# Small weights fetched one phase earlier, and a bias added per chunk instead of once, in a two-layer network

**Profile.** One profiled execution on the slowest core, in us unless ns is written; L12 is line 12 of the kernel. 1 busy time (PEld: TensorE's weight loads), 2 busy tenths in 40 slices (PEclk: granted clock), 3 DMA queues, 4 the chain that ended last, 5 costly groups with the idle time before them and its releaser, 6 DMA issues. The chain is left out here.

```text
span 1514.4 us, 20651 instructions
## 1 busy us (share of the span) xinstructions
PE 1197.7 (79%) x5833; PEld 844.8 (56%) x5835; DVE 938.7 (62%) x1865; ACT 637.3 (42%) x1496; POOL 397.1 (26%) x354
## 2 busy tenths in 40 slices
PE   2647999988999997986749661602999999999993
PEld 1435777765777766875649550301555555555552
DVE  3676888867888864443513347440377787867774
ACT  1343333332333332322225522201577777777772
POOL 1342222201222211224565344634001112020202
PEclk9787999999999998995569875755599999999997
DMA  3000100100010102930346400335010111011000
GB/s 99 0 1 29 36 31 31 36 8 23 32 36 31 33 16 86 155 92 1 104 131 200 148 1 16 103 107 158 0 47 24 42 41 44 29 36 49 28 1 1
DMA packets 103603, 78.97 MB, mean 52 GB/s; under 512 B 24683, under 2 KB 93391, under 8 KB 103404
## 3 DMA queue, kind: packets, MB, share of 16 engines
q1 hardware_dynamic: 98444, 67.27, 17.1%
q0 software_dynamic: 5088, 10.83, 2.0%
HBM read 43.02 MB, written 23.17 MB: 44 GB/s over the span
## 5 line engine op out<-in xcount | busy, mean ns | idle before, releaser
L697 POOL TENSOR_TENSOR grad_h_hl<-grad_h,grad_h_hl 128x512 fp32r<-128x512 f32 x64 | 83.1, 1298 | 346.4 <-ACT grad_h_hl L676 346.4
L2310 PE MATMUL bank<-dyn_w,expert_hidden 128*128 x320 | 136.2, 509 | 0.0
L684 ACT CAST grad_r_hl<-bank 128x128 fp32r<-128x128 f32 x64 | 17.1, 267 | 220.7 <-PE bank L647 220.7
L2193 POOL DMA_INDIRECT out<-result,row_number x40 | 39.6, 990 | 195.3 <-DVE result L2440 186.2
L2426 DVE TENSOR_SCALAR softplus<-ctrl_b 128x1152 f32<-128x1152 f32 (+1 forms) x40 | 28.6, 714 | 78.6 <-ACT ctrl_b L2394 78.6
L639 PEld LDWEIGHTS bank<-grad_hT,theta_proj 128*128 128x128 f32 x512 | 67.3, 192 | 6.6 <-ACT grad_hT L679 1.2
L639 PE MATMUL bank<-grad_hT,theta_proj 128*128 128x128 f32 x512 | 68.1, 276 | 0.0
L1484 ACT ACTIVATE moe_hT<-bank,b_by_feature 128x128 f32<-128x128 f32 x156 | 44.6, 369 | 54.6 <-PE bank L1452 54.6
L706 DVE SCALAR_TENSOR_TENSOR grad_s<-grad_sig,bank 128x512 f32<-128x512 f32 x64 | 44.0, 688 | 36.5 <-ACT grad_sig L670 36.5
L620 PE MATMUL bank<-grad_dval,grad_k 128*128 128x512 f32 x128 | 65.4, 592 | 0.0
L622 PE MATMUL bank<-grad_dgate,grad_k 128*128 128x512 f32 x128 | 65.3, 592 | 0.0
(11 more groups left out here) (485 smaller groups left out, 3432.7 us busy)
## 6 DMA issues: line engine op xcount, KB each, us to landing
tile_w<-expert_w_rows SPq DMA_DIRECT2D x80, 128.0 KB, 2.4
tile_w1T<-w1T_rows SPq DMA_DIRECT2D x39, 256.0 KB
grad_kT<-kT SPq DMA_DIRECT2D x66, 128.0 KB, 2.0
token_rows_sorted<-zeros SPq DMA_DIRECT2D x1, 5440.0 KB, 52.2
grad_k<-ktok SPq DMA_DIRECT2D x64, 64.0 KB, 1.8
w_natural<-L_ffn_w SPq DMA_DIRECT2D x16, 256.0 KB, 5.9
token_rows<-token_rows_sorted SPq DMA_DIRECT2D x10, 288.0 KB, 5.4
sorted_in<-zeros SPq DMA_DIRECT2D x1, 2574.0 KB, 32.8
```

Source lines behind the costliest of these rows:

```text
L697: nc.gpsimd.tensor_tensor(hp[a][:, 1, :], h[a][:, :], hp[a][:, 0, :], ALU.subtract).then_inc(m["h_low"], 1)
L2193: pool.indirect_dma_start(out=rows, out_offset=bass.IndirectOffsetOnAxis(ap=ids[:, c * CT + t:c * CT + t + 1], axis=0), in_=xx[u][:, t * P ...
L2310: last = nc.tensor.matmul(cb[:, c0:CTRL], hp[u][:, s, cols], g.w2flat[:, at], start=False, stop=True)
```

**Timings so far.**

| what | value |
|---|---|
| median of 3 runs | 1516.82 us (1513.59 to 1521.18) |
| the profiled execution's own time | 1516.17 us |
| its span | 1514.4 us |
| TensorE busy | 1197.7 us (79%) |
| VectorE busy | 938.7 us (62%) |
| ScalarE busy | 637.3 us (42%) |
| GpSimd busy | 397.1 us (26%) |
| mean granted TensorE clock | 0.867 |
| routing: a VectorE multiply of 128x256 (L159, at 980.63 us) | 0.43 us |
| dynamics: one GpSimd subtraction of a chunk (128x512, L2206) | from 1139.85 us, 1.27 us long |
| dynamics: the next VectorE instruction that begins after it (L2426) | at 1142.97 us, after 1.83 us idle |

**Computes.**

```python
# layer 0, attention: projections, then two steps of training at test time
qkv = x @ qkv_w + qkv_b                      # q, k, v of 128 features each
q = q / (norm(q) + 1e-6) * qn_scale + qn_bias     # per head, 16 heads of 8
k = k / (norm(k) + 1e-6) * kn_scale + kn_bias
theta = {'gate': ttt_gate, 'val': ttt_val, 'proj': ttt_proj}
for _ in range(2):
    theta = {n: muon_update(theta[n], grads[n]) for n in theta}
# layer 0, feed-forward: one of eight experts for each token
# layer 1, attention over the sequences, per head (diagonal scores)
scores = sum((xr @ Wq.T) * (xr @ Wk.T)) / sqrt(128)
attn = softmax(scores, axis=sequences) * sum_over_tokens(xr @ Wv.T)
# layer 1, feed-forward: two of eight experts, two steps of dynamics, refinement
logits = gelu(xf @ router_w1 + router_b1) @ router_w2 + router_b2
integrated, v = two_steps(xf, top2(softmax(logits)), sigmoid(shared_weight))
refined = gelu(integrated @ refine_w1 + refine_b1) @ refine_w2 + refine_b2
out = xf + integration_weight * refined
```

**Patch.** The loads of the projection phase's small weights are issued in the very first phase, behind those of the input and the constants. Those of Wq, Wk and Wv are issued near the end of the experts' phase; Wk and Wv are repeated for the heads by the DMA, not by VectorE. Those of the router are issued in the diagonal attention. The tiles that they fill are allocated further out. The refinement's bias is no longer added to all tiles in the routing; GpSimd adds it to each chunk of residual rows after they are read back in the dynamics, behind the chunk's subtraction of `mu` in the second step, and VectorE's last sum waits for that.

```diff
 # load_phase
             sp.dma_start(k.const[:, :], d["const"]).then_inc(loaded, 16)
+            sp.dma_start(k.qkv_w[:, :], d["L0_attn_qkv_w"]).then_inc(k.qkv_loaded, 16)
+            sp.dma_start(k.qk_bias[:, :], spread(d["L0_attn_qkv_b"][0:2 * P])).then_inc(k.qkv_loaded, 16)
...
+            sp.dma_start(k.k_scale_bias[:, 1, :], spread(d["L0_attn_kn_bias"])).then_inc(k.qkv_loaded, 16)
+            sp.dma_start(k.theta_gate[:, :], d["L0_attn_ttt_gate"]).then_inc(k.theta_loaded, 16)
...
 # qkv_phase
-                sp.dma_start(w[:, :], d["L0_attn_qkv_w"]).then_inc(loaded, 16)
...
                 wait(sp, theta_loaded, 48)
 # experts_phase, behind the last load of an expert's weights
+                sp.dma_start(k.wq[:, :], d["L1_attn_Wq"]).then_inc(da_loaded, 16)
+                for to, of in ((k.wk_repeated, d["L1_attn_Wk"]), (k.wv_repeated, d["L1_attn_Wv"])):
+                    sp.dma_start(to[:, :, :], of.unsqueeze(1).to_broadcast([HD, HEADS, HD])).then_inc(da_loaded, 16)
                 for a in range(OUTS):
                     sp.wait_ge(stored[a], 16 * len(range(a, PADDED, OUTS)))
+                sp.wait_ge(da_loaded, 48)
 # diagonal_attention_phase
-                sp.dma_start(wq[:, :], d["L1_attn_Wq"]).then_inc(loaded, 16)
-                sp.dma_start(wk[:, :], d["L1_attn_Wk"]).then_inc(loaded, 16)
-                sp.dma_start(wv[:, :], d["L1_attn_Wv"]).then_inc(loaded, 16)
+                for to, of in ((g.router_w1[:, :], d["L1_ffn_router_w1"]),
...
+                               (g.shared_weight[:, 0:1], spread(d["L1_ffn_shared_weight"]))):
+                    sp.dma_start(to, of).then_inc(router_loaded, 16)
+                sp.wait_ge(router_loaded, 80)
...
             def _(pe):
-                pe.wait_ge(loaded, 48)
-                pe.wait_ge(repeated, 2)
...
             def _(dve):
-                dve.wait_ge(loaded, 48)
-                for to, of in ((wkr, wk), (wvr, wv)):
-                    nc.vector.tensor_copy(to[:, :, :], of[:, :].unsqueeze(1).to_broadcast([HD, HEADS, HD])
-                                          ).then_inc(repeated, 1)
 # route_phase (sync; the waits for these loads of PE, ACT and DVE go too)
-                sp.dma_start(w1[:, :], d["L1_ffn_router_w1"]).then_inc(loaded, 16)
...
-                sp.dma_start(sw[:, 0:1], spread(d["L1_ffn_shared_weight"])).then_inc(loaded, 16)
 # route_phase (gpsimd)
-                pool.wait_ge(xr_ready, CHUNKS)
-                xs = g.stage[:, :, P + META:ROW]
-                c.link(nc.gpsimd.tensor_tensor(xs, xs, g.rb2[:, :].unsqueeze(1).to_broadcast([P, TILES, P]), ALU.add))
 # dynamics_phase (gpsimd, in each step)
                         nc.gpsimd.tensor_tensor(tiles(xm[u][:, :]), state_in(i, u, it), spread_row(g.mu), ALU.subtract
                                                 ).then_inc(m["xm_ready"], 1)
+                        if n >= 2:
+                            pool.wait_ge(xr_loaded[u], 16 * (i + 1))
+                            nc.gpsimd.tensor_tensor(tiles(xr[u][:, :]), tiles(xr[u][:, :]), spread_row(g.rb2), ALU.add
+                                                    ).then_inc(m["base_ready"], 1)
 # dynamics_phase (vector, refined)
-                    dve.wait_ge(xr_loaded[u], 16 * (i + 1))
+                    dve.wait_ge(m["base_ready"], 2 * i + u + 1)
```

More of the change, by code:

```diff
@@ L190, in _ @@
             sp.dma_start(k.const[:, :], d["const"]).then_inc(loaded, 16)
+            sp.dma_start(k.qkv_w[:, :], d["L0_attn_qkv_w"]).then_inc(k.qkv_loaded, 16)
+            sp.dma_start(k.qk_bias[:, :], spread(d["L0_attn_qkv_b"][0:2 * P])).then_inc(k.qkv_loaded, 16)
+            sp.dma_start(k.v_bias[:, :], d["L0_attn_qkv_b"][2 * P:3 * P].rearrange("(p a) -> p a", a=1)).then_inc(k.qkv_loaded, 16)
+            for n, name in enumerate(("qn_scale", "kn_scale", "qn_bias", "kn_bias")):
+                sp.dma_start(k.head_vectors[:, n:n + 1], d["L0_attn_" + name].rearrange("(p a) -> p a", a=1)
+                             ).then_inc(k.qkv_loaded, 16)
+            sp.dma_start(k.k_scale_bias[:, 0, :], spread(d["L0_attn_kn_scale"])).then_inc(k.qkv_loaded, 16)
+            sp.dma_start(k.k_scale_bias[:, 1, :], spread(d["L0_attn_kn_bias"])).then_inc(k.qkv_loaded, 16)
+            sp.dma_start(k.theta_gate[:, :], d["L0_attn_ttt_gate"]).then_inc(k.theta_loaded, 16)
+            sp.dma_start(k.theta_val[:, :], d["L0_attn_ttt_val"]).then_inc(k.theta_loaded, 16)
+            sp.dma_start(k.theta_proj[:, :, :], d["L0_attn_ttt_proj"].rearrange("(j p) c -> p j c", p=P)
+                         ).then_inc(k.theta_loaded, 16)
         @block.vector
@@ L267, in qkv_phase @@
     W_LOADS = 8
-    loaded, theta_loaded, xc_ready, ks_ready = (k.sem("qkv_w_loaded"), k.sem("theta_loaded"), k.sem("xc_ready"),
-                                                k.sem("k_scaled"))
+    loaded, theta_loaded = k.qkv_loaded, k.theta_loaded
+    xc_ready, ks_ready = k.sem("xc_ready"), k.sem("k_scaled")
     xn_ready, xn_transposed, xT_copied = k.sem("xn_ready"), k.sem("xn_transposed"), k.sem("xT_copied")
@@ L279, in qkv_phase @@
     with ExitStack() as ctx:
[L280 to L284, removed]
+        w, bqk, bv, kh, hv = k.qkv_w, k.qk_bias, k.v_bias, k.k_scale_bias, k.head_vectors
         hc = k.sb(ctx, "head_vectors_by_channel", [P, 4])
@@ L1367, in experts_phase @@
 def experts_phase(k, f):
-    nc = k.nc
+    nc, d = k.nc, k.dram
+    da_loaded = k.sem("wqkv_loaded")
     R = 3
@@ L1528, in _, with diagonal_attention_phase @@
                 dve.wait_ge(m["counted"], TILES)
-def diagonal_attention_phase(k):
+def diagonal_attention_phase(k, g):
     nc, d = k.nc, k.dram
     G = CT * HEADS
-    loaded, order_p = k.sem("wqkv_loaded"), k.sem("da_order_p")
+    router_loaded, order_p = k.sem("router_loaded"), k.sem("da_order_p")
     prep_done, prep_ready = k.sem("blockdiag_done"), k.sem("blockdiag_ready")
@@ L1542, in diagonal_attention_phase @@
     probs_ready, term_ready, x_ready = k.sem("da_probs_ready"), k.sem("da_term_ready"), k.sem("x3_ready")
-    counted, repeated = k.sem("x3_counted"), k.sem("wkv_repeated")
+    counted = k.sem("x3_counted")
     with ExitStack() as ctx:
-        wq, wk, wv = (k.sb(ctx, n, [HD, HD]) for n in ("wq", "wk", "wv"))
-        wkr = k.sb(ctx, "wk_repeated", [HD, HEADS, HD])
-        wvr = k.sb(ctx, "wv_repeated", [HD, HEADS, HD])
+        wq, wkr, wvr = k.wq, k.wk_repeated, k.wv_repeated
         a1 = k.sb(ctx, "wq_wk", [HD, P])
@@ L1563, in _ @@
             def _(sp):
-                sp.dma_start(wq[:, :], d["L1_attn_Wq"]).then_inc(loaded, 16)
-                sp.dma_start(wk[:, :], d["L1_attn_Wk"]).then_inc(loaded, 16)
-                sp.dma_start(wv[:, :], d["L1_attn_Wv"]).then_inc(loaded, 16)
+                for to, of in ((g.router_w1[:, :], d["L1_ffn_router_w1"]),
+                               (g.router_b1[:, :], d["L1_ffn_router_b1"].rearrange("(p a) -> p a", a=1)),
+                               (g.router_w2[:, :], d["L1_ffn_router_w2"]),
+                               (g.router_b2[:, :], spread(d["L1_ffn_router_b2"])),
+                               (g.shared_weight[:, 0:1], spread(d["L1_ffn_shared_weight"]))):
+                    sp.dma_start(to, of).then_inc(router_loaded, 16)
+                sp.wait_ge(router_loaded, 80)
             @block.gpsimd
@@ L1707, in route_phase @@
     nc, d = k.nc, k.dram
-    loaded, order_p, xf_ready = k.sem("router_loaded"), k.sem("r_order_p"), k.sem("xf_ready")
+    order_p, xf_ready = k.sem("r_order_p"), k.sem("xf_ready")
     xT_done, xT_copied, xr_ready = k.sem("r_xT_done"), k.sem("r_xT_copied"), k.sem("xr_ready")
@@ L1729, in route_phase @@
         we = k.sb(ctx, "expert_w1_by_group", [P, E, 2, P])
[L1730 to L1734, removed]
+        w1, b1, w2, b2, sw = g.router_w1, g.router_b1, g.router_w2, g.router_b2, g.shared_weight
         xc = k.sb(ctx, "r_xc", [P, CT, P])
@@ L1768, in _ @@
             def _(sp):
-                sp.dma_start(w1[:, :], d["L1_ffn_router_w1"]).then_inc(loaded, 16)
-                sp.dma_start(b1[:, :], d["L1_ffn_router_b1"].rearrange("(p a) -> p a", a=1)).then_inc(loaded, 16)
-                sp.dma_start(w2[:, :], d["L1_ffn_router_w2"]).then_inc(loaded, 16)
-                sp.dma_start(b2[:, :], spread(d["L1_ffn_router_b2"])).then_inc(loaded, 16)
-                sp.dma_start(sw[:, 0:1], spread(d["L1_ffn_shared_weight"])).then_inc(loaded, 16)
                 sp.dma_start(be[:, 0:CTRL], d["L1_ffn_expert_b2"]).then_inc(bias_loaded, 16)
@@ L1851, in _ @@
                                                ALU.mult))
-                pool.wait_ge(xr_ready, CHUNKS)
-                xs = g.stage[:, :, P + META:ROW]
-                c.link(nc.gpsimd.tensor_tensor(xs, xs, g.rb2[:, :].unsqueeze(1).to_broadcast([P, TILES, P]), ALU.add))
             @block.tensor
             def _(pe):
-                pe.wait_ge(loaded, 80)
                 def logits(t):
@@ L1888, in _ @@
             def _(act):
```

(19 more changed lines are left out.)

**Forecast.** Engines follow one another at three phase starts and one late instruction, so savings there were taken to reach the end in full; 18.8 us gained, less 1 us given back, leaves 17.8 us: 1499 us, between 1490 and 1508 us.

**After the run.** The kernel now needs 1.0% less time.

| | kernel before | changed kernel |
|---|---|---|
| median time | 1515.89 us | 1501.32 us |
| ratio, 95% interval | | 0.9896 (0.9851 to 0.9942) |
| the profiled execution's own time | 1516.17 us | 1501.35 us |
| its span | 1514.4 us | 1499.6 us |
| TensorE busy | 1197.7 us | 1202.6 us |

A forecast was written before the change was run, and what follows sets the result against it.

The forecast's parts named there:

- The projection phase: Start of the projection phase: GpSimd's first subtraction, at 22.16 us behind the small loads, starts near 15.9 us; 6.2 us gained.
- Diagonal attention: Start of diagonal attention: folding of the weights, awaited by TensorE's first transpose, can start about 4 us earlier; 3.8 us gained.
- Routing: Start of the routing: TensorE no longer waits for the last router load after its first chunk is ready; 2.2 us gained.
- The add of the whole batch in the routing: Late in the routing: without GpSimd's whole-batch bias add, VectorE's subtraction on the logits falls from 7.05 us; 6.6 us gained.
- The ten adds in the dynamics: Dynamics: ten one-chunk adds of about 1.3 us each fall into a gap of VectorE; 1 us given back for all.

**Why the prediction was right in its time, and which of its steps failed.**

The main cause of the measured gain is the loads issued a phase earlier. With the add put back in the routing and only the loads early, the kernel took 1503.4 us against 1515.9 us, 12.5 us less. With only the add moved to the dynamics and the loads left in their phases, it took 1515.7 us, no less than before. Beside the early loads, moving the add gave 2 to 6 us (1503.4 us against 1501.3 and, in a second measurement, 1497.6 us), of 5.6 us forecast. The predicted total (1499 us, a gain of 17.8 us) held within 2.3 us of the first and 1.4 us of the second measurement. That it came so close is partly luck: single executions of the changed kernel ranged from 1487.6 to 1510.8 us, and one of the five terms was too small by 3 us or more.

- **The projection phase, predicted 6.2 us,** because GpSimd's first subtraction would no longer wait for the small loads. Right. It moved from 22.16 to 15.97 us, and the last instruction of the statistics starts at 15.18 us in both kernels, so the loads queued behind the constants did not delay the statistics.
- **Diagonal attention, predicted 3.8 us,** because the weights would be folded earlier. Right. TensorE's first transpose came 3.6 us behind the statistics instead of 7.4 us, and the phase became 4.1 us shorter.
- **Routing, predicted 2.2 us,** because TensorE would no longer wait for the router's loads. Right. TensorE began 4.15 us behind the statistics instead of 6.35 us. The three terms make 12.2 us, beside 12.5 us measured (9 to 18 us by the interval of the ratio).
- **The add of the whole batch in the routing, predicted 6.6 us,** because it held VectorE's subtraction on the logits. Right for the routing: the subtraction fell from 7.05 to 0.42 us, and the stretch from the last logits to the first scattered row from 31.5 to 24.9 us. That the add holds VectorE was shown twice: with the add put back in the routing, the multiply that met it took 7.64 us and ended 0.29 us behind it; with the add cut into eight, the longest hold was 1.42 us. The Trainium skill's page "SBUF — State Buffer", in "Who interferes with whom", says that a VectorE instruction with two inputs from SBUF contends with a GpSimd instruction that reads SBUF, that the ports which they share are an exclusive lock, and that a reduction never contends on this chip. The trace agrees: 7.64 us for the multiply, 0.42 us for a reduction under the same add.
- **The ten adds in the dynamics, charged 1 us for all,** because they would fall into a gap of VectorE. This is the step that failed. Without any add the changed kernel took 1493.2 us, beside 1497.6 us with the ten adds; earlier measurements of the two gave 1489.4 and 1501.3 us. So the term is 4 to 12 us by medians, not 1 us, though the intervals of the later pair overlap. The traces show it best in the first two steps of the dynamics (a step is the time from one state written to the next), which took 48.2 us in both profiled executions with the adds and 41.5 and 41.4 us in the two without; in all four the clock was up when they began.

The charge was read from the wrong step. The prediction took a GpSimd subtraction at 1139.85 us behind which VectorE was idle:

```profile
1139.85 1.27 POOL L2206 TENSOR_TENSOR x_minus_mu<-token_rows,mu 128x512 f32<-128x512 f32 x1 [20.68 <-DVE state L2486]
1139.95 1.18 DVE L2421 CAST row_number<-row_number_f 128x4 int32<-128x4 f32 x1
1142.97 0.96 DVE L2426 TENSOR_SCALAR softplus<-ctrl_b 128x1152 f32<-128x1152 f32 x1 [1.83 <-ACT ctrl_b L2394]
```

Its source is `token_rows`: it belongs to a step that gets no add. Even there VectorE was not free beside the subtraction; a cast of four columns, 0.17 us where it meets nothing, took 1.18 us and ended 0.01 us behind the subtraction. The adds stand behind the subtractions whose source is `state`, and the same trace of the kernel before shows one of those already meeting VectorE:

```profile
1186.24 1.69 DVE L2454 TENSOR_SCALAR halt<-halt 128x4 f32<-128x4 f32 x1
...
1186.61 1.30 POOL L2206 TENSOR_TENSOR x_minus_mu<-state,mu 128x512 f32<-128x512 f32 x1
```

A rescaling of four columns that takes 0.15 us elsewhere takes 1.69 us beside that subtraction. An add right behind it makes the hold longer: in the changed kernel such a rescaling took 2.92 us. That one cost nothing, since no other engine waited for it. Where the hold fell on an instruction that ScalarE waited for, a clamp of the control values that takes 0.42 us alone, the clamp took 3.50 us and the step 22.8 instead of 20.2 us, of which the next step gave 1.2 us back.

Most of the loss in those first two steps went through the clock. Right behind the first state an add held a clamp on VectorE, which took 1.81 us instead of 0.96 us, and TensorE stood idle for 1.00 us at a matmul before which it shows no wait without the adds. Soon after, its granted clock was 0.50, the level of 1.2 GHz, for 12 us; without the adds, in the 12 us that answer to them, it was 1.00. In the two steps TensorE ran the same 181 matmuls either way but was busy 46.53 us instead of 40.66 us, so 5.9 us of the 6.7 us are slower matmuls. That idle stretch (1.00 and 0.94 us) and the fall came together in both profiled executions of the changed kernel and in neither of the two without an add. That the first caused the second is inferred from this, not shown by itself.

Part of what the dynamics gave back was not the adds' doing: the clock also fell in steps without an add, in kernels with and without them. With the add in the routing and none in the dynamics, the steps from the first to the last state took 407.7 us, longer than the changed kernel's 405.0 us, at a mean clock of 0.94 and 0.95; there the clock was still at 0.50 when the dynamics began. Without any add they took 391.9 us at 0.99. The second profiled executions of the changed kernel and of the one without an add took 401.8 us at 0.97 and 394.1 us at 0.98. How the 4 to 12 us divide between holds and clock over many executions stays open.

**What to carry to other kernels.**

A wait for a small load at the start of a phase, read as the distance from when the first data are ready to when the first instruction starts, was worth its full length here: three of them added up to 12.2 us, and the early loads alone gained 12.5 us. Work moved to GpSimd has to be placed against VectorE's instructions of exactly the steps that get it, not of a similar step, and a hold costs something only where another engine waits for the held result. Where a short idle stretch of TensorE is added inside a dense stretch, look at the granted clock behind it before calling the wait small.

**What the runs showed of the hardware.**

- The same program's time followed its mean granted clock: the changed kernel took 1490.3 us at 0.875, 1501.3 us at 0.864 and 1510.8 us at 0.856. This spread of 20 us is larger than any single term of the change.
- Two GpSimd instructions back to back, 1.30 and 1.29 us long, held one VectorE instruction through both (3.50 us). When eight adds each waited on a semaphore for the one before, VectorE came in between them, and no instruction took longer than 1.42 us.
